# Expert slots of 128 rows computed with stationary weights, deeper buffers for the slots' rows, and another order of scatter and gather

**Profile.** How to read it: one execution, slowest core, us unless ns; L and a number is a source line. 1 busy time by engine, 2 the same in 40 slices (tenths; PEclk the granted TensorE clock), 3 DMA queues, 4 the chain that set the end, 5 groups by cost and what they waited for, 6 DMA issues and landing times.

```text
span 656.2 us, 15449 instructions
## 1 busy us (share of the span) xinstructions
PE 577.4 (88%) x5212; PEld 406.2 (62%) x5212; DVE 415.5 (63%) x926; ACT 343.8 (52%) x572; POOL 396.4 (60%) x335
## 2 busy tenths in 40 slices
PE   3698777998779989897979999999999999999990
PEld 1243335776656555454546787888787787878860
DVE  5997985999868645999854454544445454445440
ACT  3987777988789845653444333343333333333420
POOL 5689999999852044232355536657566756667442
PEclk9898886999899999998999999999999999999996
DMA  8447301263347799853576546667556666657522
GB/s 257 108 70 172 65 1 26 50 141 48 50 101 216 181 240 260 216 130 102 137 124 108 90 81 99 100 91 109 88 98 105 95 105 90 108 89 106 92 33 33
DMA packets 121102, 72.44 MB, mean 110 GB/s; under 512 B 91779, under 2 KB 114246, under 8 KB 121030
## 3 DMA queue, kind: packets, MB, share of 16 engines
q1 hardware_dynamic: 101974, 44.01, 30.2%
q0 software_dynamic: 19056, 27.43, 26.0%
HBM read 29.47 MB, written 22.15 MB: 79 GB/s over the span
## 4 chain that ended last, share of the span: by engine, by line
PE 51%; DVE 18%; POOL 7%; ACT 7%; issue 5%; SPq 5%; DMA 5%; POOLq 0%; ACTq 0%; DVEq 0%
PE bank L1556 50%; DVE bank L1146 4%; SPq L555 3%; DMA out<-w_stage,map_i 3%; DVE hidden L1446 2%; DVE bank L1454 2%; PE bank L1923 1%; POOL arena L745 1%; POOL qx L656 1%; ACT arena L840 1%; POOL arena L663 1%; POOL arena L649 1%; POOL w_sh L681 1%; DVE arena L1193 1%; ACT arena L945 1%
## 5 line engine op out<-in xcount | busy, mean ns | idle before, releaser
L1556 PE MATMUL bank<-qx,arena 128*128 128x256 f16 (+1 forms) x1584 | 154.0, 276 | 3.5 <-ACT hidden L920 1.9
L769 POOL DMA_INDIRECT out<-w_stage,map_i x71 | 113.8, 1604 | 69.6 <-DMA out<-w_stage,map_i 35.9
L1556 PE MATMUL bank<-arena 128*128 128x34 f16 (+5 forms) x1282 | 118.1, 235 | 28.4 <-DMA arena<-in_bk 7.4
L1556 PEld LDWEIGHTS bank<-qx,arena 128*128 (+1 forms) x1584 | 124.9, 98 | 22.3 <-issue 7.9
L1525 DVE TENSOR_TENSOR hidden<-bank,hidden 128x512 f32<-128x512 f32 x71 | 49.1, 692 | 107.1 <-ACT hidden L1043 105.3
L1556 PEld LDWEIGHTS bank<-arena 128*128 128x128 f16 (+1 forms) x1282 | 73.7, 102 | 62.1 <-issue 25.6
L756 POOL DMA_INDIRECT qx<-rows_d,map_i x71 | 74.5, 1050 | 58.7 <-DVE lane_w L1517 36.4
L1043 ACT ACTIVATE hidden<-bank 128x512 f32<-128x512 f32 x71 | 42.4, 598 | 124.6 <-PE bank L1556 124.6
L1556 PE MATMUL bank<-arena,w_stage 128*128 x852 | 104.7, 273 | 1.3 <-ACT w_stage L1049 1.2
L1556 PE MATMUL bank<-qx,w_sh 128*128 128x512 f16 x384 | 90.2, 382 | 5.0 <-DVE hidden L1446 2.9
L1556 PEld LDWEIGHTS bank<-arena,w_stage 128*128 128x128 f16 x852 | 81.7, 98 | 18.8 <-issue 4.7
(11 more groups left out here) (193 smaller groups left out, 702.5 us busy)
## 6 DMA issues: line engine op xcount, KB each, us to landing
w_stage<-in_w_all SPq DMA_DIRECT2D x27, 512.0 KB, 3.8
out<-x_sb POOLq DMA_DIRECT2D x16, 512.0 KB, 7.0
x_sb<-in_x SPq DMA_DIRECT2D x8, 512.0 KB, 7.5
rows_d<-arena SPq DMA_DIRECT2D x8, 512.0 KB, 3.8
qx<-rows_d,map_i POOLq DMA_INDIRECT x71, 2.9
qx<-qx SPq DMA_TRANSPOSE x71, 3.2
out<-w_stage,map_i POOLq DMA_INDIRECT x71, 3.9
arena<-arena SPq DMA_TRANSPOSE x56, 2.5
```

Source lines behind the costliest of these rows:

```text
L769: pool.indirect_dma_start(out=out, out_offset=bass.IndirectOffsetOnAxis(ap=map_i[:, 1, i:i + 1], axis=0), in_=y_sb[:, r], in_offset=None, ...
L1556: return pe.matmul(o, a, b, start=first, stop=last, skip_group_check=not check)
```

**Old kernel.**

| | before |
| --- | --- |
| median of 3 runs | 656.54 us |
| profiled execution / its span | 657.94 us / 656.2 us |
| TensorE busy, 380 to 420 us and 500 to 540 us | 39.88 and 40.00 of 40 us |
| TensorE busy, 620 to 656.2 us | 18.35 of 36.2 us |
| granted TensorE clock, 380 to 620 us | 1.00 in each stretch of 40 us |
| TensorE weight loads, record of one | 98 ns (mean) |
| GpSimd, scatters x71 | 113.8 us busy; 69.6 us idle before them, 35.9 of it for the scatter before |
| GpSimd, gathers x71 | 74.5 us busy; 58.7 us idle before them, 36.4 of it for the routing weights (line 1517) |

**Task.**

```python
x = x + xattn(layernorm(x), ctx)
xf = layernorm(x).reshape(4096, 256)
shared = (silu(xf @ sh_gate.T) * (xf @ sh_up.T)) @ sh_down.T          # hidden size 512
w, idx = top_k(softmax(xf @ gate_w.T), 2);  w = w / w.sum(-1)
g = silu(einsum('td,ehd->teh', xf, eg));  u = einsum('td,ehd->teh', xf, eu)
eo = einsum('teh,edh->ted', g * u, ed)                                 # e: 8 experts
out = x + shared + sum over the row's two experts of w * eo
```

**Patch.** Small slots hold the weights stationary as well: 48 matmuls with 128 columns replace 12 with 512, the transposes and ScalarE's copy of their result are gone, and the down product reads the split hidden values directly. The bank that the transposes used joins the rotation of the down products (four banks in place of three). Buffers, for big and small slots: four and four for gathered rows (two and two before), three and two for transposed rows (two and two), three and four for results (two and two). GpSimd issues the scatter of slot n - 2 ahead of the gather of slot n + 3, and the gather of a slot waits for the use of its buffer four slots of its kind back. VectorE and ScalarE lose the waits that belonged to the transposes.

```diff
-    NBUF = 6
+    X_RING, T_RING, Y_RING = (4, 4), (3, 2), (3, 4)
+    NXT, NY = (2 * a + b for a, b in (T_RING, Y_RING))
...
-        xg_big = qx[:, 1, 0, 0:4 * 2 * RW].bitcast(F32).rearrange("p (r n) -> p r n", r=4)
-        xg_small = qx[:, 1, 1, 0:2 * 2 * RW].bitcast(F32).rearrange("p (r n) -> p r n", r=2)
-        xgt = qx[:, 0, 1, 0:NBUF * 2 * C].rearrange("p (r k t) -> p r k t", r=NBUF, k=2 * HF)
-        y_sb = stage_w[:, 0:NBUF * C].rearrange("p (r c) -> p r c", r=NBUF)
-        h_sp = stage_w[:, NBUF * C:NBUF * C + 3 * F].bitcast(F16).rearrange("p (r s n) -> p r s n", r=3, s=2)
-        ht = stage_w[:, 3072:4096].bitcast(F16).rearrange("p (r s f t) -> p r s f t", r=2, s=2, f=FC)
+        xg_first = qx[:, 1, 0, 0:6 * 2 * RW].bitcast(F32).rearrange("p (r n) -> p r n", r=6)
+        xg_more = qx[:, 1, 1, 0:6 * 2 * RW].bitcast(F32).rearrange("p (r n) -> p r n", r=6)
+        xgt = qx[:, 0, 1, 0:NXT * 2 * C].rearrange("p (r k t) -> p r k t", r=NXT, k=2 * HF)
+        y_sb = stage_w[:, 0:NY * C].rearrange("p (r c) -> p r c", r=NY)
+        h_sp = stage_w[:, NY * C:NY * C + 3 * F].bitcast(F16).rearrange("p (r s n) -> p r s n", r=3, s=2)
...
-        def buffers(n):
-            q = rank_of[n] % 2
-            return (2 * q, 2 * q + 1) if big[n] else (4 + q,)
-        def gathered(r):
-            return xg_big[:, r] if r < 4 else xg_small[:, r - 4]
+        def in_ring(n, ring):
+            q = rank_of[n] % ring[not big[n]]
+            return (2 * q, 2 * q + 1) if big[n] else (2 * ring[0] + q,)
+        def ring_sem(sems, n, ring):
+            return sems[rank_of[n] % ring[not big[n]] + (0 if big[n] else ring[0])]
+        def ring_count(n, ring, more=1):
+            return 16 * (1 + big[n]) * (rounds(n, ring) + more)
+        def rounds(n, ring):
+            return rank_of[n] // ring[not big[n]]
+        def used_before(n, ring):
+            return next(o for o in range(NSL) if big[o] == big[n] and rank_of[o] == rank_of[n] - ring[not big[n]])
+        def gathered(n):
+            r = in_ring(n, X_RING)
+            if big[n]:
+                return (xg_first if r[0] < 4 else xg_more)[:, r[0] % 4:r[0] % 4 + 2]
+            q = r[0] - 2 * X_RING[0]
+            return (xg_first, xg_more)[q % 2][:, 4 + q // 2:5 + q // 2]
+        def transposed(n):
+            r = in_ring(n, T_RING)
+            if big[n]:
+                at = (0, 2, 6)[r[0] // 2]
+                return slice(at, at + 2)
+            return slice(r[0] - 2, r[0] - 1)
...
             for n in range(NSL):
-                for r in buffers(n):
-                    sp.wait_ge(x_got[r], 16 * (uses(n) + 1))
-                    if rank_of[n] >= 2:
-                        sp.wait_ge(sp_up, last_step[same_kind(n, 2)] + 1)
-                    sp.dma_start_transpose(xgt[:, r], gathered(r)[:, 0:C].bitcast(F16)).then_inc(xt_got[r], 16)
-            for r in range(NBUF):
-                sp.wait_ge(y_out[r], 16 * sum(r in buffers(n) for n in range(NSL)))
+                if transposed(n).stop > NGB and not rounds(n, T_RING):
+                    sp.wait_ge(gu_ready, FS)
+                if rounds(n, T_RING):
+                    sp.wait_ge(sp_up, last_step[used_before(n, T_RING)] + 1)
+                sp.wait_ge(ring_sem(x_got, n, X_RING), ring_count(n, X_RING))
+                for t in range(1 + big[n]):
+                    sp.dma_start_transpose(xgt[:, transposed(n).start + t],
+                                           gathered(n)[:, t, 0:C].bitcast(F16)).then_inc(ring_sem(xt_got, n, T_RING), 16)
+            for n in range(NSL):
+                if rank_of[n] >= (NBIG if big[n] else NSM) - Y_RING[not big[n]]:
+                    sp.wait_ge(ring_sem(y_out, n, Y_RING), ring_count(n, Y_RING))
...
             def gather(n):
-                for r, i in zip(buffers(n), columns(n)):
-                    if rank_of[n] >= 2:
-                        pool.wait_ge(xt_got[r], 16 * uses(n))
-                        pool.wait_ge(sp_w, same_kind(n, 2) + 1)
+                if rounds(n, X_RING):
+                    o = used_before(n, X_RING)
+                    pool.wait_ge(ring_sem(xt_got, o, T_RING), ring_count(o, T_RING))
+                    pool.wait_ge(sp_w, o + 1)
+                for t, i in enumerate(columns(n)):
                     pool.indirect_dma_start(
-                        out=gathered(r), out_offset=None, in_=rows_d,
-                        in_offset=bass.IndirectOffsetOnAxis(ap=map_i[:, 0, i:i + 1], axis=0)).then_inc(x_got[r], 16)
+                        out=gathered(n)[:, t], out_offset=None, in_=rows_d,
+                        in_offset=bass.IndirectOffsetOnAxis(ap=map_i[:, 0, i:i + 1], axis=0)).then_inc(ring_sem(x_got, n, X_RING), 16)
             def scatter(n):
                 pool.wait_ge(sp_y, n + 1)
...
                     pool.wait_ge(out_stored, 16 * (NG + 1))
                 else:
-                    for r in buffers(n - 1):
-                        pool.wait_ge(y_out[r], 16 * (uses(n - 1) + 1))
-                for r, i in zip(buffers(n), columns(n)):
+                    pool.wait_ge(ring_sem(y_out, n - 1, Y_RING), ring_count(n - 1, Y_RING))
+                for r, i in zip(in_ring(n, Y_RING), columns(n)):
                     pool.indirect_dma_start(
                         out=out, out_offset=bass.IndirectOffsetOnAxis(ap=map_i[:, 1, i:i + 1], axis=0),
-                        in_=y_sb[:, r], in_offset=None, compute_op=ALU.add).then_inc(y_out[r], 16)
+                        in_=y_sb[:, r], in_offset=None, compute_op=ALU.add).then_inc(ring_sem(y_out, n, Y_RING), 16)
...
             for n in range(NSL):
+                if n >= 2:
+                    scatter(n - 2)
                 if n + AHEAD < NSL:
                     gather(n + AHEAD)
-                if n >= 2:
-                    scatter(n - 2)
...
-                if k >= 1 and not is_big(k - 1):
-                    m = rank_of[steps[k - 1][0]]
-                    act.wait_ge(sp_used, k)
-                    if m >= 2:
-                        act.wait_ge(sp_down, m - 1)
-                    act.copy(ht[:, m % 2], bank[4][:, :].bitcast(F16).rearrange(
-                        "p (s f t) -> p s f t", s=2, f=FC)).then_inc(sp_ht_copied, 1)
...
-                    if big[n]:
-                        dve.wait_ge(sp_used, k - 1)
-                    else:
-                        dve.wait_ge(sp_down, rank_of[n] + 1)
-                    if rank_of[n] >= 2:
-                        for a in r:
-                            dve.wait_ge(y_out[a], 16 * uses(n))
+                    r = in_ring(n, Y_RING)
+                    dve.wait_ge(sp_used, k - 1)
+                    if rounds(n, Y_RING):
+                        dve.wait_ge(ring_sem(y_out, n, Y_RING), ring_count(n, Y_RING, 0))
                     dve.wait_ge(sp_w, n + 1)
                     for t, a in enumerate(r):
-                        ins = dve.tensor_scalar(y_sb[:, a], bank[5 + n % 3][:, bass.ts(t, C)],
+                        ins = dve.tensor_scalar(y_sb[:, a], bank[4 + n % 4][:, bass.ts(t, C)],
                                                 lane_w[:, a:a + 1], None, ALU.mult)
...
             def up_small(k, e):
-                r = buffers(steps[k][0])[0]
+                at = transposed(steps[k][0]).start
                 for m in range(2):
-                    for i, (a, c) in enumerate(THREE):
-                        for hf in range(HF):
-                            ins = mm(bank[2 * m + k % 2][:, :], xgt[:, r, c * HF + hf],
-                                     w_rt[:, bass.ds(e, 1), m, a, bass.ts(hf, F)].squeeze(1),
-                                     i == 0 and hf == 0, i == 2 and hf == HF - 1)
+                    for f in range(FC):
+                        for i, (a, c) in enumerate(THREE):
+                            for hf in range(HF):
+                                ins = mm(bank[2 * m + k % 2][:, bass.ts(f, P)],
+                                         w_rt[:, bass.ds(e, 1), m, a, hf * F + f * P:hf * F + f * P + P].squeeze(1),
+                                         xgt[:, at, c * HF + hf], f == 0 and i == 0 and hf == 0,
+                                         i == 2 and hf == HF - 1)
                 ins.then_inc(sp_up, 1)
...
             def down_small(k, e):
                 n = steps[k][0]
-                m = rank_of[n]
-                pe.wait_ge(sp_ht_copied, m + 1)
-                for i, (a, c) in enumerate(THREE):
-                    for f in range(FC):
-                        ins = mm(bank[5 + n % 3][:, 0:C], ht[:, m % 2, c, f],
+                pe.wait_ge(sp_hl, k + 1)
+                for f in range(FC):
+                    for i, (a, c) in enumerate(THREE):
+                        ins = mm(bank[4 + n % 4][:, 0:C], h_sp[:, k % 3, c, bass.ts(f, P)],
                                  w_rt[:, bass.ds(e, 1), 2, a, bass.ts(f, C)].squeeze(1),
-                                 i == 0 and f == 0, i == 2 and f == FC - 1)
-                ins.then_inc(sp_down, 1)
```

(55 more changed lines are left out.)

**Outcome.** Change in run time: +7.9%.

The kernel after takes 709.2 us (median of 4 runs, 703.48 to 711.35) against 656.83 us before on the same chip: slower, ratio 1.079 with a 95% interval of 1.073 to 1.085. The profiled execution took 703.48 us with a span of 701.7 us, 45.5 us more than the span before; it is the shortest of the runs, and the medians lie further apart, 52.4 us. Some executions of any kernel fall in a slower state of the chip; a ratio is worked out from the fast ones alone, so it can differ a little from the quotient of the medians.

The account below looks back on a forecast made before the run. TensorE was taken to bound the kernel from about 380 us until the drain; 0.38 us saved in each of some 19 small slots, 7.2 us, plus perhaps another microsecond, gave 648.6 us, between 645.0 and 653.5 us.

Parts of the forecast that it names:

- TensorE bounds the kernel until the drain: From about 380 us until the last slots drain, TensorE is the limit, busy 39.88 and 40.00 of 40 us.
- The drain's scatters stay as they are, so the end moves with VectorE's result: After VectorE's result at 622.79 us the last scatters run unchanged, so the kernel's end shifts with that result.
- The transposes go, 0.45 us per small slot: In each small slot on TensorE, eight transposes leave the chain of waits, saving 0.45 us.
- The new up part should take 48 x 56 = 2.69 us, as eight transposes do: Small slot's up part on TensorE: 48 pairs at the transposes' 56 ns, about 0.07 us more than the old part.
- 0.38 us was to be gained: Net gain per small slot on TensorE, in some 19 small slots ahead of the drain, 7.2 us together.
- The strongest way to the other side, 691 us: Rival: weight loads not hidden under 128 columns, 48 take 4.7 us, 21 slots lose 1.65 us each; slower overall: 0.08.
- Scatters stay just under TensorE: Next limit: scatters of 21 small and 25 big slots take 272 us, against 279 us for TensorE's 71 steps.
- The order of scatter and gather and the buffers: Gathers no longer wait ahead of a scatter; a lag left by old gather waits may give another microsecond.

**Why the prediction was wrong.**

The main cause: TensorE's instruction stream, and not its array, sets the pace of the new small slots. The address of each weight slice depends on the slot's expert, so 32 register instructions stand among the 48 short pairs of weight load and matmul, where the old form had 8 among 12 pairs four times as long; and the expert is loaded into a register ahead of every part. A group of 48 takes 4.3 us in place of the 2.6 us of the old up part, and from 380 us on 39 gaps of about half a microsecond, 19.2 us in all, stand behind the groups and behind down parts with nothing to wait for but the stream. With the new small slots' up weights read at a fixed address, which leaves out the choice of the expert there, the 48 take 2.7 us and the kernel 661.81 us instead of 709.2; with the addresses kept but the expert loaded once per slot, the gaps go, the group falls to 3.2 us, and one run takes 660.22 us.

- **TensorE bounds the kernel until the drain.** Right, and more so after: the chain of waits lies on TensorE and its gaps from 344 us to 688 us.
- **The drain's scatters stay as they are, so the end moves with VectorE's result.** This did not hold, though the loss does not come from it. Before, the chain left TensorE's results at 622.79 us with 33.4 us to go, a run of scatters of which each waited for the landing of the one before; after, it leaves TensorE at 688 us with 13.7 us to go, as the scatters keep up with the slower TensorE. In the kernel before with the expert loaded once per slot, where TensorE is faster, 37.6 us were left. So the length of the drain goes with TensorE's pace.
- **The transposes go, 0.45 us per small slot.** Right; none is left in the chain.
- **The new up part should take 48 x 56 = 2.69 us, as eight transposes do.** This step failed, and with the next one it made the loss. The 56 ns was right for the array: with a fixed address, and with all 48 loads reading one slice of the slot's expert through one register, the groups ran at exactly that pace. But eight transposes have fixed addresses, and the group of 48 has not. The prediction took a pace of the array for the pace of a kernel that also has to work out addresses. With the measured 4.31 us a small slot loses 1.27 us where 0.38 us was to be gained.
- **Nothing was charged to the instructions between the matmuls.** The 19.2 us of gaps, against 0.7 us from 400 us on in the kernel before, had no term in the sum. The profile before gave a hint only indirectly: TensorE was busy 40.00 of 40 us, which says how full the array is and not how little room its instruction stream has. Loading the expert once per slot in the old kernel showed that room: it gained 0.7% (0.4 to 1.0%).
- **The strongest way to the other side, 691 us: a weight load isn't hidden and costs its recorded 98 ns.** The size came nearer than the forecast, but the mechanism is refuted: the same 48 loads of different slices, at fixed addresses, are hidden at 56 ns a pair. The Trainium skill's TensorE: Matmul & The Clock Gate, section Back-to-back issue gap, would have about 81 ns for such a stream of pairs, near the 90 ns after; the run with fixed addresses shows 56 ns, so the nearness is by chance.
- **Scatters stay just under TensorE.** They did, as TensorE became slower: they wait 119.3 us for VectorE's results. That it held so is luck and no test of the step. With the fixed address and one load per slot together, where the groups keep the predicted 2.7 us, the time was 654.0 us and not the predicted 648.6: TensorE waited 6.2 us for transposed rows, held up in part behind gathers and scatters. The old small slots with one load per slot took 652.25 us, so the prediction's gain does not appear even where its matmuls were right.
- **The order of scatter and gather and the buffers** were given a microsecond at most: with the old small slots put back and the new order and buffers kept, the kernel takes 657.67 us against 657.6 us, ratio 1.001 (0.998 to 1.005).

What stays open: how the loss divides between register instructions and loads. Taking either away gives back nearly all of the profiled loss (spans of 660.2 and 658.5 us against 701.7), probably since each lets the stream run ahead again; the two do not add up.

**What to carry to other kernels.**

Before splitting a matmul into shorter ones, count what else TensorE's program holds between them: with operands addressed by a run-time index, each new slice brings a register instruction, and four times the matmuls brought four times of those. Measure a pace on a stretch with the same kind of addresses and long enough to use up the instructions queued ahead; a burst of eight shows the array's pace alone. Gaps whose releaser is "issue", in the middle of a stretch where data and buffers are ready, pointed to the instruction stream here, and loading a run-time index once and keeping it in a register is a cheap cure: here it gave back 49 of the 52 us lost, in one run, though no gain over the kernel before.

**What the runs showed of the hardware.**

- TensorE hides a weight load under a matmul of 128 columns: 48 pairs, each with another weight slice than the pair before it, start every 56 ns at a granted clock of 1.00, though the record of one load is 98 ns; so do pairs whose address is taken from a register.
- Once the stream has no lead, six pairs with four register instructions among them take 0.52 us against 0.33 us at 56 ns a pair, with starts up to 0.13 us apart. With a lead the same instructions cost nothing that shows: 34 pairs in a row started at 56 ns with their register instructions among them.
- Taking away 96 loads of an index into a register, with the two register instructions behind each, took the time from 709.2 to 660.22 us (one run), some 0.5 us for each, where the stream was the limit; where it almost kept up, in the kernel before, the same 96 were worth 5 us.
